# Last convolution with the additions first and the steps a slot apart; in the third convolution VectorE subtracts the means

### What is the reference?

```
# third convolution, x normed over its channels (c)
dots = einsum('bcp,bcq->bpq', xf, xf); norms = sqrt(sum(xf*xf, 1))
sim = square(relu(dots / max(norms_p * norms_q, 1e-8)))
tx = einsum('oc,bcq->boq', W, xf) + bias
out = einsum('bpq,boq->bop', sim, tx)
# expert layer: the tokens normed again, softmax gate, the best 2 of E experts weighed
# fourth convolution
cos = einsum('bnc,bcm->bnm', x_1, x_2)       # both divided by the image's norm
s = max(cos, 0) ** 2
t = relu(batchnorm(einsum('oc,bchw->bohw', conv_w, x) + conv_b))
y = einsum('bnm,bmc->bnc', s, t.reshape(b, hw, c))
```

### Which lines change?

In the third convolution the subtraction of the mean goes from POOL's `c2_norm` to the end of DVE's `c2_stats`, two tiles per image, into a ring of eight tiles (`m.xc[:, k:k+2]`); `c2_mv` is signalled behind it. The subtraction for super-block 0 of the next experts goes from POOL (`centre(0)`, j = 8) to DVE (j = 7), and POOL waits for it on a new semaphore, `c2_centred`.

In the fourth convolution the lists and leads become: PE outputs -6, tokens +2, dots +1, conv -4; ACT rectified -5, relu 0, places +2; DVE add -7, square 0. The loop has two slots more, and every routing step on PE, ACT and DVE stands two slots later. POOL's own list there is as before.

```diff
--- before.py
+++ after.py
@@ -1592,7 +1592,9 @@
     o.then_apart(ins, m)
     for t in range(2):
         ins = dve.bn_aggr(m.mv[:, k + t, :], m.stats[:, k + t, :])
-    ins.then_inc(s.c2_mv, 1)
+    o.then(ins)
+    dve.tensor_tensor(m.xc[:, k:k + 2, :], m.X[:, 2 * i:2 * i + 2, :], bcast(m.mv[:, k:k + 2, 0:1], [P, 2, C]), ALU.subtract)\
+        .then_inc(s.c2_mv, 1)
 
 
 def c2_norm(pool, m, s, i):
@@ -1602,13 +1604,11 @@
     wait_apart(pool, m, s.c2_mv, i + 1)
     pool.tensor_scalar(m.veps[:, 0:2], m.mv[:, k:k + 2, 1], 1e-6, 1.0, ALU.add, ALU.mult)
     o.then(pool.tensor_scalar(m.veps[:, 2:4], m.mv[:, k:k + 2, 1], float(C), 1e-30, ALU.mult, ALU.max))
-    pool.tensor_tensor(m.rstd[:, 0:4], m.veps[:, 0:4], m.minus_half[:, 0:4], ALU.pow)
-    o.then(pool.tensor_tensor(m.xc[:, 0:2, :], m.X[:, 2 * i:2 * i + 2, :], bcast(m.mv[:, k:k + 2, 0:1], [P, 2, C]),
-                              ALU.subtract))
+    o.then(pool.tensor_tensor(m.rstd[:, 0:4], m.veps[:, 0:4], m.minus_half[:, 0:4], ALU.pow))
     if i >= 2:
         pool.wait_ge(s.c2_nt, i - 1)
     for a in range(2):
-        ins = pool.tensor_tensor(m.an[:, i % 2, :, a, :], m.xc[:, 0:2, :],
+        ins = pool.tensor_tensor(m.an[:, i % 2, :, a, :], m.xc[:, k:k + 2, :],
                                  bcast(m.rstd[:, 2 * a:2 * a + 2].unsqueeze(2), [P, 2, C]), ALU.mult)
     ins.then_inc(s.c2_xn, 1)
 
@@ -1747,6 +1747,10 @@
             router_stats(0)
         elif j == 6:
             router_moments(0)
+        elif j == 7:
+            dve.wait_ge(s.f_mv, 2 * SUPERS + 1)
+            dve.tensor_tensor(m.fxc[:, :, :], m.X[:, 0:ST, :], bcast(m.fmv[:, :, 0:1], [P, ST, C]), ALU.subtract)\
+                .then_inc(s.c2_centred, 1)
         elif j == 11:
             rank(0)
         elif j == 12:
@@ -1762,13 +1766,13 @@
         if i >= 2:
             c2_norm(pool, m, s, i)
 
-    scale, centre, norm_tokens = ffn_pool_norm(pool, m, s, 2)
+    scale, _, norm_tokens = ffn_pool_norm(pool, m, s, 2)
 
     def also(j):
         if j == 7:
             scale(0)
         elif j == 8:
-            centre(0)
+            pool.wait_ge(s.c2_centred, 1)
             norm_tokens(0)
 
     c2_slots([(norm, 3)], also)
@@ -1807,7 +1811,7 @@
 
 def c3_slots(steps, also):
 
-    for j in range(-2, IMAGES + 6):
+    for j in range(-2, IMAGES + 8):
         for step, lead in steps:
             if 0 <= j + lead < IMAGES:
                 step(j + lead)
@@ -1882,16 +1886,16 @@
             products()
         elif j == 3:
             sums()
-        elif j == 13:
+        elif j == 15:
             turn_tokens(0)
-        elif j == 14:
+        elif j == 16:
             router_logits(0)
-        elif j == 18:
+        elif j == 20:
             turn_weights(0)
 
     for sb in range(SUPERS - 1):
         gram(sb)
-    c3_slots([(outputs, -5), (tokens, 2), (conv, -4), (dots, 1)], also)
+    c3_slots([(outputs, -6), (tokens, 2), (dots, 1), (conv, -4)], also)
 
 
 def c3_act(act, nc, m, s):
@@ -1927,14 +1931,14 @@
         if j == 1:
             act.wait_ge(s.c3_gram, SUPERS)
             act.activation(m.gram[:, :], m.ps[0:C, 6, 0:C + 1], ACT.Copy).then_inc(s.c3_gram_kept, 1)
-        elif j == 13:
+        elif j == 15:
             turn_tokens(0)
-        elif j == 16:
+        elif j == 18:
             router_exps(0)
-        elif j == 18:
+        elif j == 20:
             turn_weights(0)
 
-    c3_slots([(places, 2), (rectified, -4), (relu, 1)], also)
+    c3_slots([(rectified, -5), (relu, 0), (places, 2)], also)
 
 
 def c3_dve(dve, nc, m, s):
@@ -1992,21 +1996,21 @@
             means()
         elif j == 3:
             variance()
-        elif j == 9:
+        elif j == 11:
             dve.wait_ge(s.c3_added, 4)
             router_stats(0)
-        elif j == 10:
+        elif j == 12:
             router_moments(0)
-        elif j == 15:
+        elif j == 17:
             rank(0)
-        elif j == 16:
+        elif j == 18:
             hits(0)
-        elif j == 17:
+        elif j == 19:
             combine(0)
 
     stats(SUPERS - 1)
     moments(SUPERS - 1)
-    c3_slots([(square, 1), (add, -5)], also)
+    c3_slots([(add, -7), (square, 0)], also)
 
 
 def c3_pool(pool, nc, m, s):
@@ -2091,7 +2095,7 @@
             "f_hps", "f_h2", "f_hid", "f_silu", "f_hw", "f_pw", "f_yps", "f_yt", "f_bps", "f_added"]
 SEMS = ["ld_ident", "ld_first", "ld_up", "ld_small", "codes_t", "codes_sq", "codes_n", "codes_ready", "codes_1", "codes_2", "codes_rest", "c0_z1", "c0_z2", "c0_rest",
         "c0_in", "c0_rest_in",
-        "c2_mv", "c2_xn", "c2_nt", "c2_xf", "c2_dots", "c2_least", "c2_relu", "c2_sq", "c2_lin", "c2_tx", "c2_y", "c2_added",
+        "c2_mv", "c2_xn", "c2_nt", "c2_xf", "c2_dots", "c2_least", "c2_relu", "c2_sq", "c2_lin", "c2_tx", "c2_y", "c2_added", "c2_centred",
         "c3_mv", "c3_xn", "c3_gram", "c3_gram_kept", "c3_gw", "c3_prod", "c3_sumsq", "c3_norm", "c3_bmv", "c3_brstd", "c3_shift",
         "c3_nt", "c3_xm", "c3_dots", "c3_relu", "c3_sq", "c3_t", "c3_tr", "c3_y", "c3_added",
         "c1_mv", "c1_xn", "c1_bias", "c1_nt", "c1_xf", "c1_qk", "c1_qe", "c1_vp", "c1_ve", "c1_s", "c1_mx", "c1_m", "c1_em", "c1_pm", "c1_mt", "c1_mc", "c1_q2", "c1_st", "c1_p", "c1_o", "c1_os", "c1_bc", "c1_rc", "c1_sp", "c1_att", "c1_y", "c1_added",
```

### Where does the old version spend its time?

One profiled execution on the slowest core, in us unless ns is written; L12 is line 12 of the kernel. 1 busy time (PEld: TensorE's weight loads), 2 busy tenths in 40 slices (PEclk: granted clock), 3 DMA queues, 4 the chain that ended last, 5 costly groups with the idle time before them and its releaser, 6 DMA issues. The chain is left out here.

```text
span 1055.2 us, 16663 instructions
## 1 busy us (share of the span) xinstructions
PE 864.6 (82%) x5582; PEld 407.7 (39%) x5588; DVE 525.0 (50%) x1845; ACT 426.0 (40%) x777; POOL 414.5 (39%) x533
## 2 busy tenths in 40 slices
PE   4768676888688888987786989999999987678985
PEld 1222222222455565654221875333322345552221
DVE  6787854554234545444453534637464442224543
ACT  3112113564335555442552532434343333335662
POOL 0343443556333333241434853353735440104552
PEclk9988877999559999886786956999999997558997
DMA  9410002222000000000423002132322200002332
GB/s 180 71 22 10 8 8 84 82 81 81 1 1 2 2 3 2 2 2 2 141 85 99 1 1 97 49 110 72 91 82 87 65 1 1 1 4 78 105 111 68
DMA packets 48701, 52.57 MB, mean 50 GB/s; under 512 B 18838, under 2 KB 27178, under 8 KB 48618
## 3 DMA queue, kind: packets, MB, share of 16 engines
q1 hardware_dynamic: 47594, 50.46, 17.4%
q0 software_dynamic: 1024, 1.05, 0.5%
HBM read 49.78 MB, written 1.70 MB: 49 GB/s over the span
## 5 line engine op out<-in xcount | busy, mean ns | idle before, releaser
L773 PE MATMUL ps<-xT,wall 64*128 64x512 f32 x576 | 171.1, 676 | 5.6 <-ACT work L892 3.3
L778 PE MATMUL ps<-work,down 128*64 128x512 f32 x576 | 166.2, 659 | 6.7 <-POOL work L1135 6.0
L892 ACT ACTIVATE work<-ps,b1t 128x512 f32<-128x512 f32 x160 | 100.2, 684 | 81.2 <-PE ps L773 81.1
L1009 DVE TENSOR_TENSOR work<-aq,ps 128x512 f32<-128x512 f32 x128 | 82.2, 683 | 97.4 <-PE ps L773 92.8
L1128 POOL TENSOR_TENSOR work<-xT,cwb 128x512 f32<-128x512 f32 x64 | 81.2, 1272 | 104.4 <-PE ps L773 79.3
L887 ACT ACTIVATE aq<-ps 128x512 f32<-128x512 f32 x128 | 69.4, 595 | 119.1 <-PE ps L773 119.0
L1147 POOL TENSOR_TENSOR work<-work 128x512 f32<-128x512 f32 x56 | 71.0, 1268 | 84.0 <-DVE work L1035 81.7
L773 PEld LDWEIGHTS ps<-xT,wall 64*128 64x128 f32 x576 | 54.2, 205 | 112.7 <-issue 107.9
L1035 DVE SCALAR_TENSOR_TENSOR work<-ps,b1t,cwb 128x512 f32<-128x512 f32 x64 | 47.9, 748 | 81.5 <-PE ps L778 67.5
L773 PE MATMUL ps<-work,wall 64*128 64x512 f32 x256 | 73.6, 652 | 9.9 <-DVE work L1009 5.3
L778 PEld LDWEIGHTS ps<-work,down 128*64 128x64 f32 x576 | 30.1, 140 | 94.9 <-issue 36.7
(11 more groups left out here) (245 smaller groups left out, 1516.9 us busy)
## 6 DMA issues: line engine op xcount, KB each, us to landing
cwb<-weight_rows SPq DMA_DIRECT2D x320, 128.0 KB, 3.0
wall<-in_L_ffn_w_dram SPq DMA_DIRECT2D x4, 512.0 KB, 10.5
wall<-in_L_ffn_W_dram SPq DMA_DIRECT2D x4, 256.0 KB, 9.4
out_dram<-tokens SPq DMA_DIRECT2D x8, 128.0 KB, 1.7
tokens<-in_x_dram SPq DMA_DIRECT2D x1, 896.0 KB, 5.5
ak<-in_L_conv_emb_dram SPq DMA_DIRECT2D x2, 256.0 KB
down<-in_L_ffn_W_dram SPq DMA_DIRECT2D x2, 256.0 KB
down<-in_L_ffn_w_dram SPq DMA_DIRECT2D x1, 512.0 KB
```

The lines of the kernel that those rows point to most:

```text
L773: ins = pe.matmul(m.ps[:, bank + half, :], m.wall[r, at + g * P:at + (g + 1) * P], x[r, :], start=True, stop=True)
L778: ins = pe.matmul(m.ps[half * C:half * C + C, bank, :], m.down[l][:, n % G, :], m.hid[:, n % 3, half, :], start=start, stop=True, skip_gro ...
L892: act.activation(m.hid[:, n % 3, half, :], m.ps[:, 2 * (n % 2) + half, :], ACT.Gelu, bias=bias)\
L1009: dve.tensor_tensor(m.hid[:, n % 3, half, :], m.silu[:, n % 2, half, :], m.ps[:, 2 + half, :], ALU.mult)\
```

### What were the times without the change?

| what | value |
|---|---|
| runs, us | 1050.66, 1045.32, 1056.51 (median 1050.66) |
| profiled execution, us | 1056.99, its span 1055.2 |
| mean granted TensorE clock | 0.843 |
| busy: PE, PE weight load, DVE, ACT, POOL | 864.6, 407.7, 525.0, 426.0, 414.5 us |
| third convolution | from 578.6 to about 648.1 us of the span |
| fourth convolution | from 860.9 to 950.6 us of the span |

### Did it help?

Faster: a run takes 3.8% less time than it did.

The changed kernel takes **1015.44 us** (median of four executions: 1016.17, 1004.32, 1014.71, 1021.0) against 1051.51 us for the kernel before on the same chip: ratio **0.9624, 95% interval 0.9524 to 0.9724**, faster. Its profiled execution took 1016.17 us (span 1014.3, mean granted clock 0.875). Forecast were 1018 us, 1000 to 1035. The saving is in the two stages that were changed, but not in the shares forecast.

What follows compares the result with a forecast made beforehand. The prediction took a serial chain through the engines to bound the fourth convolution. Savings of 31.8 us there and 1.2 in the third took the median's 1050.66 to 1017.7, say 1018 us; range 1000 to 1035.

Steps and rivals of the forecast that it cites:

- Slots 6 to 13: Fourth convolution: eight slots of 2.54 us, 20.3, plus 1.7 for statistics and moments and 2.9 for two low-clock slots.
- P: Fourth convolution: PE's own work in a slot, 2.3 us at 2.4 GHz, 4.0 at 1.2 GHz.
- Slot 14: Fourth convolution: the slot without tokens, 2.3 us.
- Slots 15 to 19: Fourth convolution, loop conv, rectified, conv: five slots of 1.8 us, plus logits, turn and table load, 10.7 us.
- Rival B: Fourth convolution's clock stays low: slots 6 to 13 take 4.0 us each, 15 to 19 2.3; 1031 us; chance 0.22.
- Slots 20 to 22: Fourth convolution's end, with the weights' turn and the two extra slots: 3.3 us.
- rival E: Nothing gained: an unseen loop keeps the fourth convolution's slot at 5.8, or later experts lose it; 1046 to 1052; chance 0.05.
- scale(0): Third convolution: POOL's routing scale still starts near 604.7, as DVE reaches the moments about 1.3 us later.
- POOL's step: Third convolution: POOL's time per image falls from 2.87 to about 2.45 us, losing one subtraction of 0.40.
- rival C: Third convolution keeps its clock if PE's stand at slot 9 falls well below 2 us: 16 less, 1002; chance 0.15.
- The price of the subtraction on DVE: Third convolution: DVE's new subtraction per image takes 0.6 us, between 0.29 and 1.2.
- Rival D: Third convolution: POOL holds every DVE subtraction for 1.2 us and the clock falls early; 1044, with B 1058; chance 0.03.

Runs made afterwards that it cites:

- e2: Kernel before with the fourth convolution's new order and leads alone, third convolution as before; 1025.56 us, ratio 0.975.
- e12: The changed kernel, unaltered, measured again in a later comparison; 1013.27 us, ratio 0.9601.
- e9: Kernel before with two unread matrix products at the end of each of slots 8 and 9 of the third convolution; 1042.35 us against 1058.12, ratio 0.9838.
- e8: Changed kernel with the third convolution's routing one slot later, except statistics and moments; 1014.04 us, ratio 0.9581.
- e1: Kernel before with the third convolution's change alone (subtractions on VectorE), fourth convolution as before; 1040.91 us, ratio 0.9856.
- e5: Kernel before with only VectorE's addition put ahead of the squares and a slot later in the fourth convolution; 1060.13 us, ratio 1.0022.
- e10: Changed kernel with ScalarE's relu first in the fourth convolution and two unread products at the third's slot 8; 1007.97 us, ratio 0.9557.
- e4: Changed kernel with VectorE's order turned round in the fourth convolution, square(j) and then add(j-7); 1038.7 us, ratio 0.9832.
- e3: Kernel before with two unread matrix products at the end of slot 8 of the third convolution alone; 1053.32 us, ratio 0.9984.

### Why was the prediction right, and where not?

*The fourth convolution* was right in mechanism and size: 29.7 us saved, 31.8 forecast. From the stage's start its outputs(0) came after 16.5 us (forecast 16.7). The terms:

- Slots 6 to 13: 887.53 - 864.59 = 22.9 us, forecast 24.9. The slot is 2.66 and not 2.54, because **P was mis-sized**. In the changed kernel PE's outputs start at 867.34 and its conv ends at 869.98, so P is 2.64 and not 2.3: outputs and tokens take the 1.06 of the forecast, dots and conv 1.58 for its 1.25. The other part of the loop, from conv's end to the next outputs, is 2.68 for 2.67. (2.64 + 2.67) / 2 = 2.66. The forecast's 2.54 does not follow from its own terms: (2.3 + 2.67) / 2 is 2.49. The two slots at low clock, 2.9 us of the sum, did not occur in this execution before slot 14; in the profiles of e2 and e12 the clock did fall in that place, for 6 and 7 us. The statistics cost about 1.1 us (outputs 877.97 to 881.66) and the moments nothing visible, where the forecast had 1.7 for both. One thing I had not listed: POOL held DVE's square once, by 0.6 us, below.
- Slot 14: 2.1 for 2.3.
- Slots 15 to 19: 904.56 - 889.66 = 14.9 us, forecast **10.7**. Here the rival's price (B: 2.3 a slot) was the right one: the clock fell at 889.9 and stayed low for 20 us. conv took 1.22 us where it takes 1.03 at full clock, and the logits 1.89:

```profile
894.64 1.22 PE L1866 MATMUL ps<-aq,w_l 64*128 64x256 f32 x2 [0.58 <-ACT tr L1925]
895.79 1.89 PE L715 MATMUL ps<-wg,xT 128*128 128x16 f32 x8
897.60 1.12 PE L1876 MATMUL ps<-pt,tr 128*64 128x128 f32 x8
```
- Slots 20 to 22: 3.5 for 3.3.

Together 2.1 us longer than forecast from the stage's start: -0.2 - 2.0 - 0.2 + 4.2 + 0.2, within rounding. So the near hit of the stage is in part two errors of opposite sign, in slots 6 to 13 and 15 to 19. Rival B as a whole did not occur, and nothing of rival E's hidden loop was seen.

*The third convolution* was wrong: 15.1 us and not 1.2. The steps up to the stand were nearly right. scale(0) came at 605.70, forecast 604.7 on a stage that starts 1.4 us later; the stand was 1.62, forecast 1.8; the second one was gone. POOL's step did not fall to 2.45: it is 2.75 (596.63 to 599.38), with 0.34 of waiting for the new subtraction, while PE's dots come every 2.71 us. The step that failed is the last, "the clock falls near 611 as before". I set the point of rival C at "well below 2 us"; it was passed at 1.62, in part of the executions. Rival C named the mechanism and nearly the price (16 less; 1002 with the forecast of the fourth), and e9's whole times speak for it on the kernel before. It deserved more than 0.15.

That the total still came near the forecast is in part luck. The two changed stages gave 44.8 us in the profiles, forecast 33.0. Of the excess, 3.9 us went in the stages that were not changed, and 4.7 since the one profile lay above its median by more than the other. Between the profiles it is 40.8 us, between the medians 36.1.

*The price of the subtraction on DVE.* Forecast 0.6, between 0.29 and 1.2; measured 0.32 on average and at most 0.47. The nearest row by shape was right for most of them, and the hold of the earlier trace rows applied only in part: in the rows the subtraction ends 0.14 us behind the multiplication beside it, and the multiplications are short (two in 0.76 us). DVE reached the moments 0.9 us later than before, counted from the stage's start (604.97 for 602.70), where 1.3 was forecast; that is what POOL's 1.15 us of waiting are spent on. Rival D did not occur, but its price does exist: in e8 one subtraction took 1.05 us, beside POOL's norm over a tile of 512 (last section). The page of the Trainium skill named in the forecast, "GPSIMD Engine Reference", Key points, speaks of contention when a DVE instruction has two SBUF inputs. The rows in the last section agree, and show that it depends on what POOL does at that time.

*The clock.* In e1 PE was busy 16.90 of 16.90 us and was granted 0.50, in e5 85.12 of 86.40 us at 0.50; so activity did not bring the clock back at once. In e9 and e10, where TensorE was given more work, it did not fall at the filled places. "TensorE: Matmul & The Clock Gate", Part 1, of the Trainium skill has activity release the throttle. The traces agree in part: e10 and the second half of e9 fit it, the stretches of e1 and e5 do not.

### What carries over to other kernels?

Draw the loop from an instruction back to itself through the engines' lists and count the slots that it spans. Going from one slot to two halves the loop's share of each slot, but only when every link is moved: with one link left behind nothing was gained (e4, e5). Where the granted clock falls behind a stand of TensorE, price that stand by what the low clock costs (7 to 41 us of 1.2 GHz here) and not by its own length. Fill every stand of the stage, or the fall may move to the next, as in e3. The executions of a kernel with such a stand can differ by 29 us, as e12's do, so compare the spread and not only the median.

### What did the runs show of the hardware?

POOL and DVE hold each other, but not always. In the changed kernel's fourth convolution DVE's square, 0.69 us elsewhere, took 1.26 us beside POOL's subtraction and norm over a tile of 512. The subtraction took its usual 1.05, the norm 1.37, where it took 1.04 in the third convolution:

```profile
885.56 1.05 POOL L1095 TENSOR_TENSOR fxc<-X,fmv 128x512 f32<-128x512 f32 x1
885.90 1.26 DVE L1953 TENSOR_TENSOR pt<-mt 128x512 f32<-128x512 f32 x1 [2.20 <-ACT mt L1914]
886.69 1.37 POOL L1103 TENSOR_TENSOR fxn<-fxc,frstd 128x512 f32<-128x512 f32 x1
```

And DVE holds POOL: an instruction of 128x2 that takes 0.19 us elsewhere took 0.48 beside DVE's new subtraction for the experts. It ended at 608.31, just behind that subtraction's end at 608.27.

```profile
607.58 0.69 DVE L1752 TENSOR_TENSOR fxc<-X,fmv 128x512 f32<-128x512 f32 x1
607.83 0.48 POOL L1605 TENSOR_SCALAR veps<-mv 128x2 f32<-128x2 f32 x1 [0.22 <-DVE xc L1596]
```

The new subtraction of the slots, 0.29 us by itself, shows when. Begun in the midst of POOL's power (605.98 to 607.62) it took its 0.29. Begun beside POOL's multiplications it took 0.47, to 601.94, just behind their end at 601.80:

```profile
601.04 0.76 POOL L1611 TENSOR_TENSOR xn<-xc,rstd 128x128 f32<-128x128 f32 x2
601.47 0.47 DVE L1596 TENSOR_TENSOR xc<-X,mv 128x128 f32<-128x128 f32 x1
...
605.98 1.64 POOL L1091 TENSOR_TENSOR frstd<-fveps,minus_half 128x8 f32<-128x8 f32 x1
607.37 0.29 DVE L1596 TENSOR_TENSOR xc<-X,mv 128x128 f32<-128x128 f32 x1
```

In e8 it began beside POOL's norm over 512 elements and took 1.05 us, to 607.30; the norm ended at 607.15:

```profile
606.11 1.04 POOL L1103 TENSOR_TENSOR fxn<-fxc,frstd 128x512 f32<-128x512 f32 x1
606.25 1.05 DVE L1596 TENSOR_TENSOR xc<-X,mv 128x128 f32<-128x128 f32 x1
```

Whether the number of elements or the kind of operation decides wasn't tried.

The low level also lasts differently behind one and the same code of the third convolution: 17 us in e1 and e12 but 41 in e4; 41 in the kernel before and in e2, but 92, from the stage's start, in e5.
